# The second norm's statistics on two engines, Wo scaled by ScalarE, and one sigmoid ahead of the data moves

**Profiler page.** The page is one execution under the profiler, slowest core; times in us unless marked ns, Lnnn a source line. Parts: engine busy times, 40 slices in busy tenths (PEclk is TensorE's granted clock), DMA queues, the critical chain, the costliest instruction groups (busy, mean ns, idle before and its releaser), DMA issues.

```text
span 541.0 us, 7184 instructions
## 1 busy us (share of the span) xinstructions
PE 520.2 (96%) x2598; PEld 442.0 (82%) x2598; DVE 440.3 (81%) x858; ACT 242.7 (45%) x490; POOL 68.2 (13%) x75
## 2 busy tenths in 40 slices
PE   7998799999999999999999999999999999999997
PEld 7876588998878987888878988699887898788887
DVE  7798999699668995899858998589976899587574
ACT  5643224321983229541494316923098322973020
POOL 3085120003000020001200021000300003000110
PEclk9997999999999999999999999999999999999999
DMA  7910030111401113012301024010140110000202
GB/s 272 334 57 30 10 145 12 41 39 40 155 1 40 59 46 130 1 40 78 131 26 34 7 79 156 1 39 28 53 156 0 40 59 20 0 2 1 78 2 78
DMA packets 15652, 34.07 MB, mean 63 GB/s; under 512 B 1664, under 2 KB 1664, under 8 KB 15488
## 3 DMA queue, kind: packets, MB, share of 16 engines
q1 hardware_dynamic: 15616, 33.61, 17.1%
HBM read 25.18 MB, written 8.42 MB: 62 GB/s over the span
## 4 chain that ended last, share of the span: by engine, by line
PE 68%; ACT 16%; DVE 10%; issue 4%; DMA 1%; SPq 0%; ACTq 0%; DVEq 0%
PE psum_m L842 10%; PE psum_m L843 10%; PE psum_m L844 10%; ACT stats_bc L413 6%; PE psum_i L842 3%; PE psum_f L842 3%; PE psum_f L844 3%; PE psum_f L843 3%; PE psum_t L842 3%; PE psum_t L844 3%; PE psum_t L843 3%; ACT outb L413 3%; PE psum_i L844 3%; PE psum_i L843 3%; PE psum_g L842 3%
## 5 line engine op out<-in xcount | busy, mean ns | idle before, releaser
L842 PE MATMUL psum_i<-xnT_h,wproj_h 128*128 128x512 f32 x128 | 52.4, 409 | 11.1 <-DVE value L601 11.1
L842 PE MATMUL psum_m<-wffn_h,x2T_h 128*128 128x324 f32 x188 | 59.0, 314 | 0.0
L843 PE MATMUL psum_m<-wffn_l,x2T_h 128*128 128x324 f32 x188 | 58.3, 310 | 0.0
L844 PE MATMUL psum_m<-wffn_h,x2T_l 128*128 128x324 f32 x188 | 58.2, 310 | 0.0
L842 PE MATMUL psum_f<-xnT_h,wproj_h 128*128 128x512 f32 (+1 forms) x132 | 52.3, 396 | 2.3 <-DVE xnT_l L585 2.2
L601 DVE TENSOR_TENSOR value<-psum_i,value 128x512 f32<-128x512 f32 x32 | 22.0, 689 | 37.6 <-ACT value L436 37.6
L843 PE MATMUL psum_f<-xnT_l,wproj_h 128*128 128x512 f32 (+1 forms) x132 | 51.7, 392 | 0.0
L844 PE MATMUL psum_f<-xnT_h,wproj_l 128*128 128x512 f32 (+1 forms) x132 | 51.7, 391 | 0.0
L843 PE MATMUL psum_i<-xnT_l,wproj_h 128*128 128x512 f32 x128 | 51.5, 402 | 0.0
L844 PE MATMUL psum_i<-xnT_h,wproj_l 128*128 128x512 f32 x128 | 51.5, 402 | 0.0
L842 PE MATMUL psum_g<-xnT_h,wproj_h 128*128 128x512 f32 x128 | 51.1, 399 | 0.0
(11 more groups left out here) (174 smaller groups left out, 1268.5 us busy)
## 6 DMA issues: line engine op xcount, KB each, us to landing
x_seq<-in_x SPq DMA_DIRECT2D x7, 1024.0 KB, 5.4
xT<-in_xT SPq DMA_DIRECT2D x7, 1024.0 KB, 7.6
out<-outb SPq DMA_DIRECT2D x28, 256.0 KB, 2.0
stats_bc<-stats_row SPq DMA_DIRECT2D x7, 512.0 KB, 3.5
xn<-in_wffn SPq DMA_DIRECT2D x2, 648.0 KB, 5.2
x_seq<-in_x SPq DMA_DIRECT2D x4, 256.0 KB, 3.7
x<-in_wo SPq DMA_DIRECT2D x1, 1024.0 KB, 5.9
out<-x SPq DMA_DIRECT2D x4, 256.0 KB, 2.0
```

Of the source, the lines that this page charges most:

```text
L842: nc.tensor.matmul(dst, lh, rh, start=start and t == 0, stop=False)
L843: nc.tensor.matmul(dst, lh, rl, start=False, stop=False)
L844: last = nc.tensor.matmul(dst, ll, rh, start=False, stop=stop and t == len(terms) - 1)
```

**Timings so far.**

| what | value |
|---|---|
| median of 3 runs | 541.46 us (541.0 to 543.2) |
| the profiled execution: its own time, its span | 542.75 us, 541.0 us |
| TensorE (PE) busy | 520.2 us, 96% |
| VectorE (DVE) busy | 440.3 us, 81% |
| ScalarE (ACT) busy | 242.7 us, 45% |
| GpSimd (POOL) busy | 68.2 us, 13% |
| bn_stats of the second norm, L707 | 32 instructions, 22.2 us |
| residual into x1, L704 | 24 instructions from psum_m, 17.7 us; 8 from psum_t, 5.7 us |
| ScalarE's moves, L413 | 192 instructions, 79.6 us |
| granted TensorE clock | 0.99 of full speed |

**Task.**

```python
n1 = layernorm(x)
i = silu(n1 @ Wi) * sigmoid(-(n1 @ Wf))
a = sigmoid(n1 @ Wf)
o = scan(a, i)                     # h_t = a_t * h_(t-1) + i_t along the 2048 tokens
g = n1 @ Wg
o = o * rsqrt(mean(o * o) + 1e-5) * g_norm_weight * silu(g)
x = x + o @ Wo
n2 = layernorm(x)
probs = softmax(n2 @ gate_w.T)     # 8 experts, the best two, weights scaled to sum 1, times 16
x = x + n2 @ W.T + sum over the two experts of weight * (n2 @ A_e.T) @ B_e.T
```

**Change tried.**

- For all blocks but the last, the instruction that forms x1 also sums it along the row (accum_out). ScalarE makes minus the mean from the sum, then the sum of squares of x1 minus the mean by an activation with accum_out, then variance plus epsilon. bn_stats, bn_aggr and the addition of epsilon leave VectorE there. The squares themselves go to a buffer that nobody reads.
- Wo was scaled by g_norm_weight on GpSimd and its low part made there. Now ScalarE makes the high part with the scale in its copy, in four pieces, and VectorE the low part, scale and subtraction in one instruction, in four pieces.
- GpSimd's other subtractions of weights are cut into pieces (1, 4, 4 and 2). The split of the second half of the feed-forward weights and of B comes later in ScalarE's order, after chunk 3.
- In chunk 1 of a block with moves, the sigmoid of i comes ahead of the first eight moves instead of after them; in chunk 0 it stays behind eight.

```diff
 @block.sync
-            sp.wait_ge(s_wlo_pool, 2)
+            sp.wait_ge(s_wlo_pool, POOL_FFN0)
             load_group(G_FFN1)
 @block.gpsimd
             def split_weights(g):
                 _, raw, hi, lo, _ = GROUPS[g]
-                if g == G_WO:
-
-                    pool.wait_ge(s_stage[g], 16)
-                    pool.wait_ge(s_gn, 16)
-                    for k in range(NK):
-                        part = raw[:, k * D:(k + 1) * D]
-                        nc.gpsimd.tensor_scalar(part, part, gn[:, k:k + 1], 1.0, ALU.mult, ALU.mult).then_inc(s_gnw, 1)
-                    pool.wait_ge(s_gnw, NK)
-                pool.wait_ge(s_whi, g + 1)
-                nc.gpsimd.tensor_tensor(lo, raw, hi.bitcast(F32), ALU.subtract).then_inc(s_wlo_pool, 1)
+                width = raw.shape[1] // PIECES[g]
+                pool.wait_ge(s_whi, (g if g < G_WO else g - 1) + 1)
+                for i in range(PIECES[g]):
+                    cols = slice(i * width, (i + 1) * width)
+                    nc.gpsimd.tensor_tensor(lo[:, cols], raw[:, cols], hi[:, cols].bitcast(F32),
+                                            ALU.subtract).then_inc(s_wlo_pool, 1)
...
             split_weights(G_FFN0)
-            split_weights(G_WO)
 @block.scalar
+            def scale_wo(ks):
+
+                _, raw, hi, _, _ = GROUPS[G_WO]
+                act.wait_ge(s_stage[G_WO], 16)
+                act.wait_ge(s_gn, 16)
+                for k in ks:
+                    cols = slice(k * D, (k + 1) * D)
+                    nc.scalar.activation(hi[:, cols], raw[:, cols], ACT.Copy, scale=gn[:, k:k + 1]).then_inc(s_wohi, 1)
...
+            def norm2_squares(b, n):
+
+                act.wait_ge(s_x1, NT * b.j + n + 1)
+                if n == 0 and b.j > 0:
+                    act.wait_ge(s_xn2, NT * b.j)
+                nc.scalar.activation(mv2[:, n, 0:1], sum2[:, n:n + 1], ACT.Copy, scale=-1.0 / D).then_inc(s_nmean2, 1)
+                act.wait_ge(s_nmean2, NT * b.j + n + 1)
+                if n > 1:
+                    act.wait_ge(s_ssq2, NT * b.j + n - 1)
+                nc.scalar.activation(unread(n), x1[:, n, :], ACT.Square, bias=mv2[:, n, 0:1],
+                                     accum_out=ssq2[:, n:n + 1]).then_inc(s_ssq2, 1)
+                act.wait_ge(s_ssq2, NT * b.j + n + 1)
+                nc.scalar.activation(ve2[:, n:n + 1], ssq2[:, n:n + 1], ACT.Copy, bias=EPS, scale=1.0 / D).then_inc(s_ve2, 1)
...
                     forget(now, c)
-                    if prev is None and c > 0:
-                        split_weights((G_FFN0, G_WO, G_FFN1)[c - 1])
-                    if moves and c < 2:
+                    if prev is None and c == 1:
+                        split_weights(G_FFN0)
+                    if prev is None and c == 2:
+                        scale_wo((0, 1))
+                    if moves and c == 0:
                         x2_moves(prev, c, (0, 1))
                     put(now, c)
+                    if moves and c == 1:
+                        x2_moves(prev, c, (0, 1))
                     if moves and c == 0:
                         x2_moves(prev, c, (2, 3))
                     if prev is None and c == 0:
                         split_weights(G3)
-                    if prev is None and c == 3:
-                        split_weights(G_B)
+                    if prev is None and c == 2:
+                        scale_wo((2, 3))
                     output_gate(now, c)
...
                     og_hi(now, c)
+                    if prev is None and c == 3:
+                        split_weights(G_FFN1)
+                        split_weights(G_B)
...
                 if nxt is not None:
                     for k in range(2):
                         t1_hi(now, nxt, k)
+                    for n in range(NT):
+                        norm2_squares(now, n)
 @block.vector
+            def split_wo():
+
+                _, raw, hi, lo, _ = GROUPS[G_WO]
+                for k in range(NK):
+                    cols = slice(k * D, (k + 1) * D)
+                    dve.wait_ge(s_wohi, k + 1)
+                    nc.vector.scalar_tensor_tensor(lo[:, cols], raw[:, cols], gn[:, k:k + 1], hi[:, cols].bitcast(F32),
+                                                   ALU.mult, ALU.subtract).then_inc(s_wolo, 1)
...
+                if b is not LAST:
+                    nc.vector.scalar_tensor_tensor(x1[:, n, :], bank_wo(n)[:, :], rr[:, n:n + 1], x[b.par][:, n, :],
+                                                   ALU.mult, ALU.add, accum_out=sum2[:, n:n + 1]).then_inc(s_x1, 1)
+                    return
...
                 nc.vector.tensor_scalar(dst, x1[:, n, :], mv2[:, n, 0:1], rstd2[:, n:n + 1],
-                                        ALU.subtract, ALU.mult).then_inc(s_xn2, 1)
+                                        ALU.subtract if b is LAST else ALU.add, ALU.mult).then_inc(s_xn2, 1)
...
                     if c == 2 and prev is None:
                         norm1_send(nxt)
+                        split_wo()
 @block.tensor
-                pe.wait_ge(s_wlo_pool, 3)
+                pe.wait_ge(s_wolo, NK)
                 pe.wait_ge(s_oglo, NK - 1)
```

More of the change, by code:

```diff
@@ L120, in hgrn_lora_moe @@
         bn2, mv2, ve2, rstd2 = (sb(n, s) for n, s in (("bn2", [P, NT, 6]), ("mv2", [P, NT, 2]), ("ve2", [P, NT]), ("rstd2", [P, NT])))
+        sum2, ssq2 = sb("sum2", [P, NT]), sb("ssq2", [P, NT])
         ms, rr = sb("ms", [P, NT]), sb("rr", [P, NT])
@@ L183, in hgrn_lora_moe @@
         s_ident, s_quads = sem("ident_zeroed"), sem("quads_made")
-        s_gnw = sem("wo_scaled")
+        s_wohi, s_wolo = sem("wo_hi"), sem("wo_lo")
         s_table = sem("sigmoid_table_loaded")
@@ L207, in hgrn_lora_moe @@
         s_x2sq, s_x2mv = sem("x2_squares_transposed"), sem("x2_squares_moved")
+        s_nmean2, s_ssq2 = sem("minus_mean2_ready"), sem("ssq2_done")
         s_bn2, s_mv2, s_ve2, s_xn2 = sem("bn2_done"), sem("mv2_done"), sem("ve2_ready"), sem("xn2_ready")
@@ L227, in hgrn_lora_moe, with unread @@
             stats_bc[:, :, :, :].rearrange("p n s t -> p (n s t)"), outb[:, :, :].rearrange("p n d -> p (n d)"))]
+        def unread(n):
+            return stats_bc[:, n % 2 * 2:n % 2 * 2 + 2, :, :].rearrange("p n s t -> p (n s t)")
         def out_tile(b, n):
@@ L258, in hgrn_lora_moe @@
         s_stage = [sem(f"weights{g}_loaded") for g in range(len(GROUPS))]
-        BY_POOL = (0, G_FFN0, G_WO, G_FFN1, G_B)
+        PIECES = {0: 1, G_FFN0: 4, G_FFN1: 4, G_B: 2}
+        POOL_F0 = PIECES[0]
+        POOL_FFN0 = POOL_F0 + PIECES[G_FFN0]
+        POOL_ALL = sum(PIECES.values())
         block = ctx.enter_context(nc.Block())
@@ L385, in split_weights @@
                 _, raw, hi, _, _ = GROUPS[g]
[L386 to L389, removed]
+                act.wait_ge(s_stage[g], 16)
                 nc.scalar.activation(hi, raw, ACT.Copy).then_inc(s_whi, 1)
+            def scale_wo(ks):
[5 more added lines that the diff above has]
+                    nc.scalar.activation(hi[:, cols], raw[:, cols], ACT.Copy, scale=gn[:, k:k + 1]).then_inc(s_wohi, 1)
             def first_t1_hi(n):
@@ L708, in residual @@
                 dve.wait_ge(s_zero, 1)
-                dve.wait_ge(s_bn2, NT * b.j + n + 1)
+                dve.wait_ge(s_bn2, n + 1)
                 nc.vector.bn_aggr(mv2[:, n, :], bn2[:, n, :]).then_inc(s_mv2, 1)
-                dve.wait_ge(s_mv2, NT * b.j + n + 1)
+                dve.wait_ge(s_mv2, n + 1)
                 nc.vector.tensor_scalar(ve2[:, n:n + 1], mv2[:, n, 1:2], EPS, None, ALU.add).then_inc(s_ve2, 1)
@@ L718, in norm2_apply @@
                     if is_block(b, 0):
-                        dve.wait_ge(s_wlo_pool, len(BY_POOL))
+                        dve.wait_ge(s_wlo_pool, POOL_ALL)
                     elif is_block(b, 1):
@@ L873, in projection @@
                     if (c, q) == (0, QF):
-                        pe.wait_ge(s_wlo_pool, 1)
+                        pe.wait_ge(s_wlo_pool, POOL_F0)
                     else:
@@ L893, in expert_first @@
                 if n == 0 and is_block(b, 0):
-                    pe.wait_ge(s_wlo_pool, len(BY_POOL))
+                    pe.wait_ge(s_wlo_pool, POOL_ALL)
                 terms = [(x2T_h[:, k, tok(n)], x2T_l[:, k, tok(n)], wffn_h[:, k, HALF:FW], wffn_l[:, k, HALF:FW])
```

**Estimate beforehand.** The prediction took TensorE, busy for 96% of the span, to bound the kernel, so only shorter waits count. Its sum was 541.5 - 7.9 - 4 = 529.6 us, so about 530, range 526 to 536.

**Effect.** The edit saved 0.73% of the run time.

The changed kernel took 538.02 us (median of 6 runs, 537.81 to 539.7) against 542.38 us for the kernel before (6 runs, 541.0 to 543.2): ratio 0.9927, 95% interval 0.9907 to 0.9947. That is faster, by about 4.4 us. The forecast was 530 us, 526 to 536, a gain of about 12 us.

The account below looks back on a forecast made before the run.

Parts of the forecast that it names:

- minus 7.9 us: Blocks with ScalarE moves: the sigmoid ahead of the moves removes TensorE's wait for the second projection's bank, 7.9 us together.
- all six waits: TensorE's waits for the second projection's bank, one per block with ScalarE moves, 1.31 us each, 7.9 us together.
- zero: Second norm: its statistics leave VectorE, 1 us a tile, but no TensorE wait hangs on them, so no gain booked.
- slacks of about half a microsecond: Before a block's first sigmoid: room said to absorb the fourth tile's squares on ScalarE, perhaps 0.2 us late.
- the strongest way to the other side: ScalarE waits for the fourth tile's residual and squares, each block's sigmoids start over 2 us late: 545 us; slower 0.04.
- minus 4 us: First block: Wo's work off GpSimd shortens TensorE's waits behind VectorE; 4 us booked of a possible 5.4 us.
- VectorE's stall: First block: a tiny VectorE instruction takes 3.82 us inside GpSimd's Wo subtraction; 3.7 us of stall was to go.
- these collisions: The other weights' collisions between GpSimd and VectorE: said to move later, with no cost booked.

**Why the prediction was wrong.**

The direction was right, the size was not: 538.0 us measured, 530 forecast, and the range, 526 to 536, ended 2 us short of it. The main cause is that a block was bounded twice. TensorE's 1.31 us wait for the bank of the projection i was real and the change removed it, but a second loop, through ScalarE's moves, VectorE's chain of the next block's norm statistics and expert inputs, the output additions and TensorE's product with Wo, had the same length of 64.3 us. With the sigmoid's place changed alone, a block stayed at 64.28 us (64.26 before) and the wait reappeared as 0.86 us for the LoRA inputs and 0.49 us for the output addition. Moving 3.4 us of first-norm statistics out of VectorE's chain, alone, gave 542.08 against 542.86 us, no difference; the two edits together gave 532.75 against 542.33 us and a block of 62.55 us.

The measured gain is made up so: the sigmoid's place 2.0 us (542.33 to 540.29), the weights' work of the first block 4.2 (to 536.07), the squares on ScalarE minus 2.0 (to 538.02). The forecast had 7.9, 4 and 0.

Point by point:

- "The sigmoid ahead of the moves frees the bank 3.5 us sooner, more than the 1.31 needed, so minus 7.9 us." This step failed. The mechanism up to the bank was right: all six waits are gone. But the step took a wait's length for its worth, and the gain ends at the next loop's slack. That could be seen before: the output addition ended at 313.27 and TensorE's product with Wo began at 313.42. Six times 1.31 us was booked; with the sigmoid's place changed alone the time fell by 2.0 us, none of it in the repeating blocks, which came to 64.28 us each. With the second loop shortened as well, a block fell by 1.71 us, more than the 1.31 shown: matmuls in a row start 0.23 us apart but are shown as 0.40 us long, and the wait cost 1.57 us from start to start.
- "The second norm's statistics leave VectorE, and no wait of TensorE hangs on them; zero." Right, as far as the runs show. With the statistics back on VectorE and all else as changed, the kernel took 536.07 us, about 2 us less than the changed kernel, so VectorE's relief of 30 us bought nothing on balance. No run has the relief without the squares on ScalarE.
- "The squares end about when the block's first sigmoid is due, perhaps 0.2 us late, inside slacks of about half a microsecond." The size was right and the slack was not there. A block takes 64.55 us with the squares and 64.29 without, 0.26 us apart; the sigmoid starts the second loop, and that loop had no slack. Once more at the start: in block 1 the first sigmoid ran at 70.08 with the squares and at 64.88 without, and TensorE waited 1.9 us for it. That was the mechanism named as the strongest way to the other side (ScalarE in order, its sigmoids over 2 us late). It happened once instead of in seven blocks, and 0.7 us of it was left at block 2's first sigmoid (130.25 against 129.51).
- "VectorE loses 3.7 us of stall and 2 us of idleness in the first block and gains 3 us of work; minus 4 us." Right in size: between the kernel before with the sigmoid's place changed (540.29 us) and the changed kernel without the squares (536.07 us) lie 4.2 us. That VectorE's stall was the cause is likely but not shown apart, as the change also cut the other weights' subtractions into pieces and moved two splits later. In the profiles TensorE's start of block 1 moved from 66.02 to 60.43 and block 2's first sigmoid came 4.7 us earlier, up to 1.5 us of it from the clock: before, block 1's first sigmoid ran 4.58 us after TensorE's start at a granted clock of 0.64, and 3.07 us after it at 1.00 in another kernel with the same instructions there. The 3.82 us instruction takes 0.17 us with Wo off GpSimd, and VectorE's four pieces took 2.70 us. The collisions did move later: GpSimd's split of the second feed-forward half took 7.42 us in four pieces, 2.99 us in one before, and VectorE's 1.2 us instructions beside it up to 1.91 us. TensorE's wait into block 1 is 3.1 us now, 2.2 before. The prediction put these collisions at nothing. The Trainium skill's page "SBUF — State Buffer", section "SBUF: two separate sides", says that some VectorE instructions (those with two SBUF inputs or in a two-port mode) and GpSimd's take a shared pair of ports, which the first of them holds for its whole instruction. The traces agree: VectorE's 3.82 us instruction ended with GpSimd's 4.57 us one (both at about 41.96). That this instruction was in a two-port mode no run here shows.

The stretch from block 7's first sigmoid to the end became 1.65 us shorter (84.75 to 83.1), the same with the sigmoid's place changed alone. Block 7 has no next block whose norm statistics VectorE would make, and none of TensorE's five waits for the LoRA inputs and five for the output addition falls in it, so there the gain in chunk 1 reached the end.

**What to carry to other kernels.**

A wait of the busiest engine says roughly how much could be won, not how much will be; compare starts with starts, as the shown idle time left out a sixth of this one (1.31 us shown, 1.57 from start to start). Before booking it, take every other place in the period where that engine's instruction starts within a few tenths of a microsecond after the one it depends on: there a second loop of the same length may lie that shows no wait. A wait that moves from one line to another while the block's period stays the same is the sign of it. As each engine here worked its instructions in order, even one that is idle half of the time can make a block late by small dependent work ahead of the instruction that starts it: here about 2 us in all, while the second loop had no slack. Placing that work behind the block's first sigmoids is the thing to try; no run here did.

**What the runs showed of the hardware.**

A subtraction on GpSimd of 1,296 columns took 2.99 us in one instruction, and VectorE's product beside it 2.38 us instead of 0.69. In four instructions of 324 columns it took 4.80 us beside the same product, which took 1.11 us, and the scan after it, and 7.42 us beside VectorE's 1,024-column subtractions and products from SBUF (1.2 us each when alone, up to 1.91 us here). In these runs cutting let VectorE through sooner and made GpSimd's work longer: GpSimd's root for the residual came at 62.52, and the residual waited 1.7 us for it.

A sum along the row in VectorE's residual instruction costs nothing like a pass of its own: 0.75 us as before, and a read of the accumulator of 0.08 us behind it. On ScalarE the read takes 0.19 us, and the square with a bias from memory and a sum 0.73 us against 0.63 us without both. The pointer makes the difference: the copy of Wo with its scale from memory and no sum also took 0.73 us, a plain copy of as many columns 0.63. The Trainium skill's page "ScalarE: Activation LUTs", section "What ACT_TABLE_LOAD costs", says that each operand read from a pointer adds about 93 ns; the 0.10 us here agree.

TensorE's granted clock fell in the first block after waits, but not after every one: after the 2.22 us wait into block 1 it was 0.64 for the next 4.6 us in the kernel before, and after a wait of 3.08 us at the same place it was 1.00 for the next 5.6 us in the changed kernel. Such a fall at the start of block 1 made its first sigmoid 1.5 us later.
